# The rest of a weight block, subtracted in pieces of 256 columns

## The diff under test

`minus_hi_pieces` issues the subtraction of a weight block in pieces of 256 columns, one after the other on VectorE; the semaphore `w_lo` is signalled by the last. It takes the place of `minus_hi` in the `raw` and `split` steps. The subtractions of activations keep `minus_hi`.

```diff
+PIECE = 256
...
+            def minus_hi_pieces(dst, full, hi):
+
+                cols = dst.shape[1]
+                for c in range(0, cols, PIECE):
+                    at = slice(c, min(c + PIECE, cols))
+                    last = minus_hi(dst[:, at], full[:, at], hi[:, at])
+                return last
...
                     src, hi, lo, (p0, p1) = raw_parts(r)
-                    minus_hi(lo[p0:p1], src[p0:p1], hi[p0:p1]).then_inc(w_lo, 1)
+                    minus_hi_pieces(lo[p0:p1], src[p0:p1], hi[p0:p1]).then_inc(w_lo, 1)
...
                     dve.wait_ge(w_hi, raw_number(k))
-                    minus_hi(ring[k % SLOTS][:, 1], raw[:, k % 2], ring[k % SLOTS][:, 0]).then_inc(w_lo, 1)
+                    minus_hi_pieces(ring[k % SLOTS][:, 1], raw[:, k % 2], ring[k % SLOTS][:, 0]).then_inc(w_lo, 1)
```

## What the kernel has to compute

```python
B, NUM_TABLES, VOCAB, D = 2048, 26, 12500, 128
x = numerical_input                                   # 2048 x 13
for w, b in bot_params:                               # 512, 256, 128
    x = jax.nn.relu(x @ w.T + b)
emb = jax.vmap(lambda tbl, idx: tbl[idx])(emb_tables, categorical_inputs.T)
concat = jnp.concatenate([x[:, None, :], jnp.transpose(emb, (1, 0, 2))], axis=1)
inter = jnp.einsum('bnd,bmd->bnm', concat, concat)
ti, tj = jnp.tril_indices(NUM_TABLES + 1, -1)
y = jnp.concatenate([x, inter[:, ti, tj], pad], axis=1)   # 2048 x 480
for w, b in top_params[:-1]:                          # 1024, 1024, 512, 256
    y = jax.nn.relu(y @ w.T + b)
w, b = top_params[-1]
return y @ w.T + b                                    # 2048 x 1
```

## The kernel as it stood

| what | value |
|---|---|
| median of 3 runs | 649.37 us (647.54 to 649.50) |
| the profiled execution | 648.41 us, span 646.6 us |
| TensorE matmuls busy | 598.6 us (93%) |
| VectorE busy | 443.6 us (69%), 1312 instructions |
| ScalarE busy | 348.8 us (54%) |
| GpSimd busy | 419.1 us (65%) |

### One profiled run, no edit

One profiled execution on the slowest core, in us unless ns is written; L12 is line 12 of the kernel. 1 busy time (PEld: TensorE's weight loads), 2 busy tenths in 40 slices (PEclk: granted clock), 3 DMA queues, 4 the chain that ended last, 5 costly groups with the idle time before them and its releaser, 6 DMA issues.

```text
span 646.6 us, 12768 instructions
## 1 busy us (share of the span) xinstructions
PE 598.6 (93%) x4688; PEld 566.7 (88%) x4688; DVE 443.6 (69%) x1312; ACT 348.8 (54%) x964; POOL 419.1 (65%) x425
## 2 busy tenths in 40 slices
PE   2777858989999999999999999999999999999997
PEld 1556647989999998999899999999999999998997
DVE  5887675895877677766677677766776677666322
ACT  3655664674656465556555555655564656464212
POOL 6777777777767777777777777777777777300000
PEclk9998956996999999999999999999999999999999
DMA  4453681289854995299728981698359944873390
GB/s 134 119 173 86 176 316 46 51 275 352 332 208 133 323 332 199 78 325 330 251 54 295 329 307 52 245 330 301 110 180 319 324 159 132 313 282 139 121 368 33
DMA packets 30705, 139.56 MB, mean 216 GB/s; under 512 B 8851, under 2 KB 9107, under 8 KB 18355
## 3 DMA queue, kind: packets, MB, share of 16 engines
q1 hardware_dynamic: 17332, 111.46, 48.0%
q0 software_dynamic: 13312, 27.29, 14.7%
HBM read 126.12 MB, written 12.59 MB: 215 GB/s over the span
## 4 chain that ended last, share of the span: by engine, by line
PE 77%; POOL 8%; DVE 7%; issue 3%; ACT 3%; DMA 1%; ACTq 0%; POOLq 0%
PE mp L681 20%; PE mp L682 19%; PE mp L683 19%; PE gp L787 8%; POOL G L402 7%; PE tp L771 7%; PE tp L796 3%; DVE X L619 3%; DMA G<-tables,idx_all 1%; PE tp L807 1%; ACT staged L481 1%; DVE B L564 1%; DVE A L564 1%; ACT R L546 1%; DVE B L573 1%
## 5 line engine op out<-in xcount | busy, mean ns | idle before, releaser
L402 POOL DMA_INDIRECT G<-tables,idx_all x416 | 416.5, 1001 | 137.7 <-issue 118.3
L481 ACT ACTIVATE staged<-mp,biases 128x256 f32<-128x256 f32 (+1 forms) x200 | 99.7, 501 | 184.8 <-PE mp L683 181.4
L538 ACT ACTIVATE X<-gp 32x108 f32<-32x108 f32 (+1 forms) x512 | 129.1, 252 | 47.5 <-PE gp L787 37.8
L619 DVE TENSOR_TENSOR X<-gp,X 32x108 f32<-32x108 f32 (+1 forms) x512 | 136.2, 266 | 15.8 <-ACT X L538 7.5
L787 PE MATMUL gp<-E 128*123 128x256 f32 x512 | 86.1, 295 | 9.9 <-DVE X L619 7.2
L567 DVE SCALAR_TENSOR_TENSOR E<-E,tp 128x512 fp32r<-128x512 f32 (+1 forms) x112 | 72.1, 646 | 20.7 <-ACT E L532 19.6
L787 PEld LDWEIGHTS gp<-E 128*123 128x123 f32 x512 | 71.8, 193 | 14.9 <-DVE X L619 11.8
L681 PE MATMUL mp<-B,W 128*128 128x256 f32 (+2 forms) x272 | 81.3, 299 | 1.4 <-ACT staged L481 0.9
L573 DVE CAST A<-staged 128x256 fp32r<-128x256 f32 (+1 forms) x112 | 38.6, 344 | 64.0 <-ACT staged L481 62.8
L532 ACT ACTIVATE E<-tp 128x512 fp32r<-128x512 f32 (+1 forms) x112 | 63.6, 568 | 33.4 <-PE tp L771 33.2
L771 PE MATMUL tp<-ident,G 128*128 128x128 f32 x416 | 66.3, 283 | 14.6 <-DMA G<-tables,idx_all 10.4
(11 more groups left out here) (85 smaller groups left out, 1268.7 us busy)
## 6 DMA issues: line engine op xcount, KB each, us to landing
Wring<-w_split SPq DMA_DIRECT2D x42, 1024.0 KB
A<-w_split SPq DMA_DIRECT2D x42, 1024.0 KB
G<-tables,idx_all POOLq DMA_INDIRECT x416
raw<-wstream SPq DMA_DIRECT2D x12, 512.0 KB, 5.2
w_split<-Wring SPq DMA_DIRECT2D x6, 1024.0 KB, 6.7
w_split<-A SPq DMA_DIRECT2D x6, 1024.0 KB, 8.6
raw<-wt SPq DMA_DIRECT2D x5, 512.0 KB, 3.7
raw<-xt SPq DMA_DIRECT2D x2, 384.0 KB, 3.9
```

The source lines that it names most:

```text
L402: pool.indirect_dma_start(G[:, t * D:(t + 1) * D], None, tables, bass.IndirectOffsetOnAxis(idx_all[:, U * TABLES + t:U * TABLES + t + 1], ...
L481: act.activation(staged[:, (ns - 1) % 2, 0:w], mp[:, mp_bank(st), 0:w], ACT.Relu, bias=biases[:, col:col + 1]).then_inc(block_emptied, 1)
L538: act.activation(dst, src[:, :, 0], ACT.Copy).then_inc(gp_act, 1)
L619: last = dve.tensor_tensor(dst, src[:, :, 1], dst, ALU.add)
```

## Measured

Change in run time: -0.62%.

The kernel takes 643.99 us (median of 17 runs, 641.58 to 648.77) against 648.15 us (17 runs, 645.33 to 651.16) of the kernel before: a ratio of 0.9938, 95% interval 0.9918 to 0.9959.

What follows compares the result with a forecast made beforehand. TensorE bounds the kernel from about 170 us; before that, waits run over GpSimd's gathers, VectorE and TensorE in turn. Shorter gathers -1.9 and extra VectorE work +0.9 give -1.0 us: 649.4 to 648.4 us, range 645.6 to 650.6.

Steps and rivals of the forecast that it cites:

- the mechanism: Head and first segment: a GpSimd gather begun inside a 1024-column subtraction waits for its end; pieces should give it a turn.
- the size of what goes: Lengthened gathers on the chain exceed 0.95 us by about 2.8 us before 42 us, 1.0 between 118 and 144; 1.9 goes.
- VectorE's price of 0.9 us: Three more VectorE instructions per weight block cost 0.22 us each block; four blocks on the chain add 0.9 us.
- the streamed blocks: Chain between 118 and 144 us: lengthened gathers there exceed 0.95 us by 1.0 us, counted in what could partly go.
- the base: Whole kernel: the time before the change was taken as 649.4 us, from which 1.0 us was subtracted.
- The strongest way to the other side: All 20 blocks: GpSimd gets no turn between pieces, VectorE's extra time reaches TensorE at most blocks; +3, about 652.4 us.
- TensorE's clock: Not in the prediction; a theory of the experiments: the clock falls less often with all blocks in pieces, bringing the gain.

## Afterwards

### Why the prediction was wrong

**The main cause.** One VectorE subtraction of 1024 columns with both inputs in SBUF held up a gather that GpSimd began inside it until 0.82 us after its end. Five gathers of the first unit took 1.43 to 1.90 us for that instead of 0.95, and TensorE waited for that unit's last rows (2.61 + 0.62 us) before it could go on. (A unit is 128 samples; its 26 gathers fetch their embedding rows.) In pieces of 256 columns the gathers took 0.95 to 1.10 us, the unit's 26th and last began 3.93 us earlier (38.53 instead of 42.46 us), and the kernel took 4.2 us less (648.15 to 643.99 us, ratio 0.9938). In the two profiled executions all of that had been gained by 54 us: VectorE's first addition of pair products came 4.2 us earlier, at 49.8 instead of 54.0 us, and the spans differ by 4.1 us. That it is the head: with pieces in its ten loads alone the kernel was 0.83% faster (644.35 us), with pieces in the twelve streamed blocks alone 0.17%, not told apart from none. That it is the gathers: with all blocks in pieces and those gathers delayed by writes on GpSimd, the gain shrank from 0.62% to 0.32%, and with a longer delay the kernel was 0.34% slower than before.

**Right: the mechanism.** I read it from one pair of rows, a gather of 1.43 us that ended 0.82 us after the subtraction. It holds at all five places of the head.

**Wrong: the size of what goes, "I estimate that 1.9 us of this goes".** This is the step that failed, in two ways. I had put the lengthening of the gathers on the chain of waits at 2.8 us before 42 us and 1.0 us between 118 and 144 us, and let half of the 3.8 us go. The 2.8 us are four lengthened gathers; a fifth, 1.90 us at 38.96 us, stood in the chain too and makes them 3.76 us, and all 25 gathers ahead of the 26th were 5.1 us too long. And I let half of it stay, for other causes and for short waits at the pieces. Neither was there to that extent: each of the five began inside a subtraction of 1024 columns, and of 3.76 us only 0.42 are left; of the 5.1 us 1.2 are left, so that 3.9 us went where I had put 1.9. The list of VectorE's work in that stretch would have shown it, one row beside each gather. I cut by half for causes that I had not looked for.

**Too low, at little cost: VectorE's price of 0.9 us.** I had counted 0.22 us at each of four blocks that lie on the chain. Four pieces take 1.42 us against 1.21 to 1.22, so 0.20 us more. But with the gathers out of the way the chain of the head moved to VectorE: the four blocks are still on it, and six more with them (24.9, 28.8, 32.8, 38.1, 42.4 and 71.2 us), so about 2.0 us by the same count up to 82 us. Little of it is seen in the lead: five of these ten blocks lie between the first addition of pair products and 104 us, and there it shrank from 4.2 to 4.0 us. A block in pieces of 512 columns costs 1.28 us, and that kernel took 643.40 us; it isn't told apart from 256.

**Wrong place: the streamed blocks.** I counted 1.0 us of lengthened gathers at 118 to 144 us as part of what could go. They did get shorter (1.37 and 1.50 us before, 1.05 and 1.07 after), and GpSimd's lead grew from 3.9 us at the 26th gather to 6.2 us at the 102nd (144.12 and 137.92 us). But the rows of that gather took 7.71 us to land instead of 6.22, and the lead of the kernel stayed what the head had made it: 4.0 us where VectorE first subtracts the bottom network's output (104.4 us before), 4.3 where it does so last (590.5).

**Luck of the base.** The forecast of 648.4 us started from 649.4, the median of three runs; 17 runs give 648.15. So 1.2 of the 4.4 us between forecast and measurement are the base, and 3.2 the change.

**The strongest way to the other side didn't come.** It said that GpSimd would get no turn between pieces that follow each other at 0.34 us. Gathers under four such pieces took 0.95 to 1.10 us in the head (1.19 at most anywhere) and ended 0.81 to 0.83 us after the piece that had held them up. It does come with shorter instructions: in both kernels one gather was held through a row of SBUF additions whose starts lie some 0.2 us apart, for 3.39 us before and 3.14 after. I had not looked at that row, and no run shows whether their length or their form loses the turn.

**A rival that holds a part: TensorE's clock.** Between 45.8 and 49.6 us of the kernel before, right behind TensorE's wait for the gathers, the granted clock was 0.55 of full speed, with 0.50, the lower level of 1.2 GHz, from 47 to 49 us, and eight matmuls of 512 columns took 0.63 us; the kernel after has 1.00 at this work, and they take 0.50 to 0.39. From the last transposes to the first addition of pair products the kernel needs 7.34 us instead of 8.23, and these 0.9 us are part of the 4.2; I estimate that they come with the clock, though a shorter way over VectorE isn't told apart from it. Over all executions the mean granted clock is 0.971 before (the 40 that stand beside the experiments) and 0.975 after (17). But at like clocks the times stay apart: among executions at 0.973 to 0.976 the medians are 648.2 us before (15), 647.0 with pieces in the streamed blocks alone (8), 644.3 with pieces in the head alone (6), 643.2 for the change (7) and 649.7 with the long delay (5). And the 512-column kernel, as fast as the change, has the low stretch, only earlier (a granted clock of 0.88 between 32 and 46 us). The clock follows the waits of the schedule and adds about 1 us by this estimate; it is not the main cause.

**Open.** The short delay took away most of the gathers' lead (3.4 of 3.9 us) and only half of the gain, and the two delays moved the time by more (4.3 us) than the gather (0.9) or the transposes (2.5). How much of this is the landing of the rows, and how much the spread of the runs, wasn't settled. Nor is the lead at 54 us the whole story elsewhere: in pieces of 512 columns the first addition of pair products came only 2.2 us earlier (51.83 us), and the lead grew to 3.9 us by 101 us. Which interface of the memory is held was not tried by a run; the trace tells only that an input in PSUM didn't hold a gather up (six of six took 0.94 or 0.95 us).

### What to carry to other kernels

Where GpSimd issues indirect DMAs that somebody waits for, look for long VectorE instructions beside them that read SBUF alone (subtractions with two SBUF inputs and casts here, not the subtraction with an input in PSUM): put each lengthened gather next to what VectorE did at that moment, and if it ends at a constant distance from the end of that instruction, count its whole excess as removable, less what a piece still holds (0.42 of 3.76 us here). Cutting such an instruction costs about 0.07 us for a further piece; two and four pieces gave the same time within the noise. Finer pieces weren't tried, and there is a reason for care: pieces whose starts lie 0.34 us apart let a gather in, but a row of other instructions some 0.2 us apart held one up for 3.39 us. It pays only where the gathers are on the path, as in the head here, and the gain ends where the next engine, here VectorE itself, takes over.

### What the runs showed of the hardware

- A gather that began inside a VectorE subtraction with two inputs in SBUF ended 0.81 to 0.83 us after the end of that one instruction, whether it had 1024, 512 or 256 columns, and though the next one followed without a gap. The others behind it in the row didn't count.
- In a row of shorter ones it was otherwise: a gather that began among fifteen SBUF additions with starts 0.15 to 0.26 us apart took 3.39 us (2.97 to 3.46 in six of seven kernels) and ended 0.82 us after the last instruction of the row.
- A cast from SBUF to SBUF held a gather up in the same way: 15.04 + 1.09 us is 0.82 us after the end of a cast of 0.42 us. A subtraction of 256 columns with one input in PSUM didn't: six of six gathers that began 0.10 us inside one took 0.94 or 0.95 us.
- The wait depends on where the gather begins. One that began 0.03 us after a subtraction of 1024 columns took 0.94 us, as if alone (and the subtraction 1.28 us instead of 1.22), and one that began 0.14 us after it took 1.90. So a change of some tenths in the schedule moves a collision of 0.95 us in or out; one of five was missed in that way with pieces in the streamed blocks alone.
- VectorE lost next to nothing by letting GpSimd in: four pieces took 1.42 to 1.48 us over all runs, where a pitch of 0.34 us and 0.42 us for the last make 1.44.
